# A graph layer's adjacency product on one core: whole steps against half steps, one PSUM set against two, engine loops against none

## The chip, the core and the metric

The kernel runs on one core of one Trainium2 chip. The metric is the device time of one execution in microseconds. The work is spread over five engines that run side by side and wait for each other through semaphores: TensorE (PE: weight loads and matmuls), ScalarE (ACT), VectorE (DVE), GpSimd (POOL) and SyncE (SP, which issues the DMAs here). Below, L563 is line 563 of the kernel.

## The reference, cut to what matters

```
h = item_feat @ W_item.T + b_item            # 10000 x 128
b = x @ W_user.T + b_user                    # 10000 x 128
y = x + relu(adj @ h + b)                    # adj: 10000 x 10000, float32
out = (y - mean(y)) / sqrt(var(y) + 1e-5)    # along the 128 of each row
```

Nearly all of the time goes into `adj @ h`: 400 MB of adjacency have to be read once from HBM.

## The kernel before, in words

**Tiling.** adj is handed over transposed (items in rows) and cut into five groups of 2000 users, each row padded to 2048 columns. A group is worked off in 80 steps; a step is one tile of 128 items by 2000 users, 8000 bytes per partition, 1000 KB. PE multiplies it by the tile's h (128 items x 128) and adds the product to four PSUM banks, `acc`, of 512, 512, 512 and 464 users. 77 steps are full tiles of adj. One (X_STEP) is x transposed, multiplied by W_user, which adds the user term. One (TAIL_STEP) is the last 32 items, and the last step has 112 items.

**Precision.** Each float32 operand is split into `hi`, rounded to the matmul's own format, and `lo`, what is left. The product is h_hi x hi + h_lo x hi + h_hi x lo, so 3 x 4 banks = 12 matmuls a full step. Every loaded tile thus goes through three engines:

- SP loads it to slot j of `raw` (L171; in the last two blocks L198),
- ACT copies it to slot j of `hi`, which rounds (`round_tile`, L268),
- DVE writes `lo = raw - hi` (`subtract_step`, L387),
- PE multiplies (`multiply_step`, L563).

`raw`, `hi` and `lo` have SLOTS = 4 slots each, one step per slot. SP waits for `lo_ready` of the step four before, since DVE is the last to read raw; ACT waits for the landing and for `step_done` of the step four before, DVE for `hi_ready`, and PE for `hi_ready` ahead of its first eight matmuls and for `lo_ready` ahead of the last four.

**Group 0** also makes h: per four steps PE multiplies a batch of four item tiles into `aux`, the second PSUM tensor (L558), DVE adds the bias (`add_bias`, L415), ACT rounds it (L296) and DVE subtracts (L423). Items come in chunks of 16 tiles through `stage` (`load_items`, L166).

**Between two groups.** The last step is done bank by bank: ACT rounds, DVE subtracts and PE multiplies each bank by itself, and ACT takes the relu of a finished bank from `acc` to `relu` (L302, all four in a row ahead of the next group's second rounding). `acc` is the only set, so the next group's first step (`multiply_first_step`, L566 to L575) waits for lo of the whole step and for each bank's relu. POOL adds the residual x (`res`, L257). Before step 4 PE transposes all four banks of `res` into `aux` (L616). DVE takes the statistics in blocks 2 and 3 (L431), merges them in blocks 4 and 5 and makes the scales in blocks 6 and 7; ACT normalises in blocks 8 and 9 (L316). SP stores the group's output ahead of block 11 (step 44) in two DMAs: 15 x 128 rows of 512 bytes (L204) and the remaining 80 rows (L207).

**Loops.** Only group 0's PE code is written out. PE has one `Fori` over groups 1 to 4. ACT, DVE and SP have one over these groups too, and inside it others over blocks of four steps (SP: L228 and L232). The order of each engine's instructions is the order in which its function is written.

**The end.** After the last group POOL adds the residual of banks 0 and 3 and DVE that of banks 1 and 2; statistics, scales and outputs follow in two halves.

Of the kernel before, what the change touches and what calls it, by code (L numbers as in the profile page):

```python
# [20 lines left out]
WIDTH = [min(BANK, GROUP_USERS - n * BANK) for n in range(BANKS)]  # L40

# [4 lines left out]
H_TILES = TILES + 1  # L46

STEPS = TILES + 2
COUNTED = STEPS - 1
SLOTS = 4  # L50
BLOCKS = STEPS // SLOTS
GROUP_START = 0
FIRST_GROUP = 0
FIRST_BATCH = 0
SPECIAL = BLOCKS - 2
TAIL_SLOT, X_SLOT = 1, 2
TAIL_STEP, X_STEP = SPECIAL * SLOTS + TAIL_SLOT, SPECIAL * SLOTS + X_SLOT
# [12 lines left out]

# [4 lines left out]
STATS_BLOCKS = (2, 3)  # L75
MERGE_BLOCKS = (4, 5)
RSTD_BLOCKS = (6, 7)
NORM_BLOCKS = (8, 9)
WOVEN = 10
STORE_BLOCK = 11  # L80


def build(nc, adj_T, x_T, item_T, w_item_T, w_user_T, b_item, b_user, out):
    ctx = ExitStack()
    with ctx:
# [5 lines left out]

        raw = sb("raw", [P, SLOTS, GROUP_USERS])
        hi = sb("hi", [P, SLOTS, GROUP_USERS], F32R)
        lo = sb("lo", [P, SLOTS, GROUP_USERS], F32R)
# [30 lines left out]
        raw_loaded = [sem(f"raw_loaded{j}") for j in range(SLOTS)]  # L125
# [32 lines left out]
        def banks():  # L158
            return [(n, slice(n * BANK, n * BANK + WIDTH[n])) for n in range(BANKS)]


        @block.sync
        def _(sp):
# [5 lines left out]
            def load(g, b, j):  # L169
                row = g * ITEMS + b * (SLOTS * P) + j * P  # L170
                sp.dma_start(raw[:, j, :], adj_T[bass.ds(row, P), 0:GROUP_USERS]).then_inc(raw_loaded[j], 16)  # L171

            def load_start(g):

                for j in range(SLOTS - 1):
                    sp.wait_ge(lo_ready, g * COUNTED + (j - SLOTS + 2))
                    load(g, GROUP_START, j)
                sp.wait_ge(last_lo_ready, g * BANKS)
                load(g, GROUP_START, SLOTS - 1)

            def load_block(g, b):
                for j in range(SLOTS):
                    sp.wait_ge(lo_ready, g * COUNTED + b * SLOTS + (j - SLOTS + 1))
                    load(g, b, j)

            def load_last_blocks(g):
                for k in range(SPECIAL * SLOTS, STEPS):
                    j = k % SLOTS
                    sp.wait_ge(lo_ready, g * COUNTED + (k - SLOTS + 1))
                    if k == X_STEP:  # L190
                        source, rows = x_T[bass.ds(g * P, P), 0:GROUP_USERS], P
                    elif k == TAIL_STEP:
                        source, rows = adj_T[bass.ds(g * ITEMS + (ITEMS - TAIL), TAIL), 0:GROUP_USERS], TAIL
                    else:
                        rows = SHORT if k == LAST_STEP else P
                        first = (k if k < TAIL_STEP else k - 2) * P
                        source = adj_T[bass.ds(g * ITEMS + first, rows), 0:GROUP_USERS]
                    sp.dma_start(raw[0:rows, j, :], source).then_inc(raw_loaded[j], 16)  # L198

            def store(e, first, end):  # L200

                whole = min(end, SUBS - 1)
                rows = out[bass.ds(e * GROUP_USERS + first * P, (whole - first) * P), :]
                sp.dma_start(rows.rearrange("(s p) c -> p s c", p=P), norm[:, first:whole, :]  # L204
                             ).then_inc(out_stored, 16)
                if whole < end:
                    sp.dma_start(out[bass.ds(e * GROUP_USERS + whole * P, SUB_USERS[whole]), :],  # L207
                                 norm[0:SUB_USERS[whole], whole, :]).then_inc(out_stored, 16)


            sp.dma_start(stage[:, 0, 0:BATCH * P], item_T[:, 0:BATCH * P]).then_inc(item_first_loaded, 16)
            load(FIRST_GROUP, 0, 0)
            load_items(0, skip=BATCH)
            for j in range(1, SLOTS):
                load(FIRST_GROUP, 0, j)
            load_items(1)
            for c in range(2, CHUNKS):
                with sp.Fori(1 if c == 2 else 4 * (c - 2), 4 * (c - 1)) as b:
                    load_block(0, b)
                sp.wait_ge(h_psum_done, 4 * (c - 1))  # L220
                load_items(c)
            with sp.Fori(4 * (CHUNKS - 2), SPECIAL) as b:
                load_block(0, b)
            load_last_blocks(0)

            with sp.Fori(1, GROUPS) as g:
                load_start(g)
                with sp.Fori(1, STORE_BLOCK) as b:  # L228
                    load_block(g, b)
                sp.wait_ge(normed, g * 2)  # L230
                store(g - 1, 0, SUBS)
                with sp.Fori(STORE_BLOCK, SPECIAL) as b:  # L232
                    load_block(g, b)
                load_last_blocks(g)

            e = GROUPS - 1
            for half in range(2):
                sp.wait_ge(normed, e * 2 + half + 1)
                if half == 1:
                    sp.wait_ge(normed_too, 1)  # L240
                store(e, half * HALF_SUBS, (half + 1) * HALF_SUBS)
            sp.wait_ge(out_stored, 32 * e + 16 * 3)


        @block.gpsimd
        def _(pool):
# [6 lines left out]

            def add_residual(e, of_banks):
                for n, cols in of_banks:
                    pool.wait_ge(relu_done, e * BANKS + n + 1)
                    pool.tensor_tensor(res[:, cols], relu[:, cols], res[:, cols], ALU.add).then_inc(y_ready, 1)  # L257

            with pool.Fori(1, GROUPS) as g:
                add_residual(g - 1, banks())  # L260
            add_residual(GROUPS - 1, (banks()[0], banks()[-1]))


        @block.scalar
        def _(act):
            def round_tile(g, b, j, rows=P):
                act.wait_ge(raw_loaded[j], g * (16 * BLOCKS) + b * 16 + 16)
                act.activation(hi[0:rows, j, :], raw[0:rows, j, :], ACT.Copy).then_inc(hi_ready, 1)  # L268

            def round_step(g, b, j, rows=P):  # L270

                act.wait_ge(step_done, g * COUNTED + b * SLOTS + (j - SLOTS + 1))
                round_tile(g, b, j, rows)

            def round_special_block(g, between=lambda: None):
                round_step(g, SPECIAL, 0)
                round_step(g, SPECIAL, TAIL_SLOT, rows=TAIL)
                between()

# [5 lines left out]
            def round_last_block(g):  # L285
                for j in range(LAST_SLOT):
                    round_step(g, BLOCKS - 1, j)
# [395 lines left out]
```

## Time and profile before

| | us |
|---|---|
| median of 3 runs | 1190.15 |
| lowest, highest | 1180.06, 1193.64 |
| profiled execution: span from first to last instruction | 1175.1 |
| profiled execution: its own time | not told apart from the runs; their median is 15.05 above the span |
| PE, DVE, ACT busy in the span | 1125.3, 959.1, 811.5 |

The profile is of one execution. Its times are microseconds from the first instruction. PE is the matmuls, PEld the weight loads beside them; a name such as `lo<-raw,hi` says what an instruction writes and reads. "Idle before" is what the engine did nothing in just ahead of a group of instructions, with what ended it. The DMA share is the mean busy share of the core's 16 DMA engines.

### The profile page before, as it was taken

Reading aid. Unit: us, or ns where it says so; the run is one execution under the profiler, and the core shown is the slowest. Engines: PE = TensorE matmul, PEld = TensorE weight load, DVE = VectorE, ACT = ScalarE, POOL = GpSimd, SP = SyncE. Lnnn points to the kernel's source line nnn. Section 1 sums busy time; section 2 is a strip of 40 time slices with the busy share of each in tenths; the row PEclk is TensorE's granted clock in tenths of the full one; section 3 lists DMA queues with packets and bytes.
Section 4 is the critical chain, followed back from the end, with each engine's and each line's share of the span. In section 5 each row is a group of like instructions: output and inputs, shape, how many; then the busy total and the mean of one; then the engine's idle time right before and its main releaser. Section 6 shows DMA issues by size and latency. Waiting matters only on the chain.

```text
span 1175.1 us, 14913 instructions
## 1 busy us (share of the span) xinstructions
PE 1125.3 (96%) x4998; PEld 920.2 (78%) x4998; DVE 959.1 (82%) x689; ACT 811.5 (69%) x551; POOL 35.1 (3%) x26
## 2 busy tenths in 40 slices
PE   6999999999999999999999999999999799999995
PEld 5888888878877778788778878888777688887784
DVE  5898888978877789887778889888687888877796
ACT  5676666766786677766857786677666766766684
POOL 0000000010000000200000011000000300000000
PEclk9999999999999999999999999999999999999998
DMA  9999999889999999999999999999999999999993
GB/s 358 403 380 394 355 373 345 325 318 361 377 347 349 362 382 362 359 349 353 345 370 380 389 361 338 357 360 359 372 362 346 354 353 354 350 352 373 365 368 114
DMA packets 68481, 416.40 MB, mean 354 GB/s; under 512 B 6752, under 2 KB 17008, under 8 KB 68048
## 3 DMA queue, kind: packets, MB, share of 16 engines
q1 hardware_dynamic: 68080, 415.44, 93.2%
q8 instruction: 44, 0.72, 0.2%
q0 software_dynamic: 64, 0.07, 0.1%
q10 hardware_dynamic: 288, 0.13, 0.0%
q14 instruction: 5, 0.04, 0.0%
HBM read 410.49 MB, written 5.12 MB: 354 GB/s over the span
## 4 chain that ended last, share of the span: by engine, by line
DMA 34%; PE 31%; DVE 15%; ACT 12%; issue 5%; SPq 3%; ACTq 0%; POOL 0%; DVEq 0%; POOLq 0%
DMA raw<-adj_T 33%; PE acc L563 30%; DVE lo L387 13%; ACT hi L268 10%; SPq L207 2%; PE aux L558 1%; ACT stage L316 1%; DVE hi L396 1%; DMA b_user_col<-b_user 1%; SPq L171 1%; DVE stats L431 0%; DVE hi L395 0%; SPq L204 0%; ACT stage L302 0%; DVE res L469 0%
## 5 line engine op out<-in xcount | busy, mean ns | idle before, releaser
L387 DVE TENSOR_TENSOR lo<-raw,hi 128x2000 fp32r<-128x2000 f32 x390 | 876.3, 2257 | 194.5 <-ACT hi L268 191.8
L268 ACT ACTIVATE hi<-raw 128x2000 fp32r<-128x2000 f32 (+1 forms) x395 | 738.7, 1878 | 329.8 <-DMA raw<-adj_T 280.6
L563 PE MATMUL acc<-hi,h_hi 128*128 128x512 f32 (+1 forms) x1580 | 432.0, 392 | 19.7 <-issue 9.1
L563 PE MATMUL acc<-lo,h_hi 128*128 128x512 f32 (+1 forms) x1580 | 431.0, 391 | 5.8 <-DVE lo L387 5.6
L563 PE MATMUL acc<-hi,h_lo 128*128 128x512 f32 (+1 forms) x1580 | 428.2, 389 | 0.0
L563 PEld LDWEIGHTS acc<-hi,h_hi 128*128 128x128 f32 x1580 | 294.5, 189 | 86.7 <-ACT hi L268 15.8
L563 PEld LDWEIGHTS acc<-lo,h_hi 128*128 128x128 f32 x1580 | 295.1, 188 | 77.1 <-DVE lo L387 17.9
L563 PEld LDWEIGHTS acc<-hi,h_lo 128*128 128x128 f32 x1580 | 297.4, 188 | 61.5
L257 POOL TENSOR_TENSOR res<-stage,res 128x512 f32<-128x512 f32 (+1 forms) x18 | 33.2, 1880 | 1125.8 <-ACT stage L302 1125.8
L558 PE MATMUL aux<-w_item,stage 128*128 128x128 f32 x158 | 23.5, 298 | 8.8 <-DMA w_user<-w_user_T 5.8
L558 PEld LDWEIGHTS aux<-w_item,stage 128*128 128x128 f32 x158 | 22.8, 212 | 10.2 <-DMA w_user<-w_user_T 5.8
L316 ACT ACTIVATE stage<-aux,shift,rstd 128x128 f32<-128x128 f32 x76 | 27.5, 471 | 2.6 <-DVE shift L462 2.6
L302 ACT ACTIVATE stage<-acc,b_user_col 128x512 f32<-128x512 f32 (+1 forms) x20 | 13.3, 678 | 7.4 <-PE acc L563 7.2
L431 DVE BATCH_NORM_STATS2 stats<-aux 128x6 f32<-128x128 f32 x80 | 16.8, 280 | 0.0
L291 ACT ACTIVATE hi<-raw 112x512 fp32r<-112x512 f32 (+1 forms) x20 | 10.8, 610 | 5.2 <-DMA raw<-adj_T 5.2
L423 DVE TENSOR_TENSOR h_lo<-h_sum,h_hi 128x512 f32 (+2 forms) x20 | 13.6, 678 | 0.7 <-ACT h_hi L296 0.7
L415 DVE TENSOR_TENSOR h_sum<-aux,b_item_all 128x512 f32<-128x512 f32 (+1 forms) x20 | 13.5, 677 | 0.5 <-PE aux L558 0.5
L296 ACT ACTIVATE h_hi<-h_sum 128x512 f32 (+2 forms) x20 | 12.1, 607 | 1.0 <-DVE h_sum L415 1.0
L407 DVE TENSOR_TENSOR lo<-raw,hi 112x512 fp32r<-112x512 f32 (+1 forms) x20 | 12.2, 672 | 0.0
L396 DVE TENSOR_TENSOR hi<-raw,hi 32x2000 fp32r<-32x2000 f32 x5 | 11.2, 2231 | 0.1
L616 PE MATMUL aux<-ident,res 128*128 128x128 f32 x80 | 10.1, 275 | 0.5 <-POOL res L257 0.4
L616 PEld LDWEIGHTS aux<-ident,res 128*128 128x128 f32 x80 | 8.8, 139 | 1.9 <-POOL res L257 1.1
(29 smaller groups left out, 52.2 us busy)
## 6 DMA issues: line engine op xcount, KB each, us to landing
raw<-adj_T SPq DMA_DIRECT2D x385, 1000.0 KB, 6.9
raw<-x_T SPq DMA_DIRECT2D x5, 1000.0 KB, 4.8
raw<-adj_T SPq DMA_DIRECT2D x5, 875.0 KB, 5.9
out<-stage SPq DMA_DIRECT2D x4, 960.0 KB, 8.2
stage<-item_T SPq DMA_DIRECT2D x3, 1024.0 KB, 8.7
raw<-adj_T SPq DMA_DIRECT2D x5, 250.0 KB, 4.5
stage<-item_T SPq DMA_DIRECT2D x1, 960.0 KB, 8.8
stage<-item_T SPq DMA_DIRECT2D x1, 768.0 KB, 9.1
```

The costliest lines, as they stand in the source:

```text
L207: sp.dma_start(out[bass.ds(e * GROUP_USERS + whole * P, SUB_USERS[whole]), :], norm[0:SUB_USERS[whole], whole, :]).then_inc(out_stored, 16)
L257: pool.tensor_tensor(res[:, cols], relu[:, cols], res[:, cols], ALU.add).then_inc(y_ready, 1)
L268: act.activation(hi[0:rows, j, :], raw[0:rows, j, :], ACT.Copy).then_inc(hi_ready, 1)
L316: done = act.activation(norm[0:users, s, :], aux[0:users, n, col:col + HID], ACT.Identity, bias=shift[0:users, s:s + 1], scale=rstd[0:user ...
L387: dve.tensor_tensor(lo[0:rows, j, :], raw[0:rows, j, :], hi[0:rows, j, :].bitcast(F32), ALU.subtract).then_inc(lo_ready, 1)
L396: dve.tensor_tensor(hi[TAIL:2 * TAIL, TAIL_SLOT, :], raw[0:TAIL, TAIL_SLOT, :], rounded, ALU.subtract).then_inc(lo_ready, 1)
L415: dve.tensor_tensor(h_sum[:, 0:tiles * HID].rearrange("p (t c) -> p t c", c=HID), aux[:, bank, 0:tiles * HID].rearrange("p (t c) -> p t c" ...
L423: dve.tensor_tensor(h_lo[part].rearrange("p t c -> p (t c)"), h_sum[:, 0:tiles * HID], h_hi[part].rearrange("p t c -> p (t c)").bitcast(F3 ...
L431: done = dve.bn_stats(stats[0:users, s, :], aux[0:users, n, col:col + HID])
L558: done = pe.matmul(aux[:, q % 2, (t % BATCH) * HID:(t % BATCH + 1) * HID], stage[:, chunk % 2, at:at + P], w_item[:, :], start=True, stop= ...
L563: return pe.matmul(acc[:, n, 0:WIDTH[n]], weights, moving[0:rows, j, n * BANK:n * BANK + WIDTH[n]], start=start, stop=stop)
L616: done = pe.transpose(aux[0:users, n, col:col + HID], res[:, s * P:s * P + users], ident[:, :])
```

## The change

- A step is loaded, rounded, subtracted and multiplied in two pieces, of 1024 and 976 users (two PSUM banks each). `raw`, `hi` and `lo` have eight slots of 1024 columns each, so each takes the bytes that it took. Pieces are numbered through, u = (g * 80 + k) * 2 + h, and go to slot u % 8. SP waits for `lo_ready` of the piece eight before, ACT for `piece_done` of it.
- A full step's 12 matmuls come as 6 and 6: two banks with h_hi x hi, two with h_lo x hi, two with h_hi x lo.
- `acc` has two sets of four banks, and group g uses set g % 2. `aux` is gone: h goes to two banks of set 1 in group 0, and the transposes go into the banks of the group that they belong to. A group's first step is a step like others.
- No engine has a loop: all five groups are written out on all engines.
- What belongs to the group before is spread: relu of one bank each at steps 3 to 6 (ACT), residual at 4 to 7 (now DVE; POOL has it only for banks 0 and 3 of the last group), transposes of one bank each at 8 to 11, statistics at 11 to 14, merges at 15 and 16, the root at 19, the scale for all 16 rows of users at once in six parts at 20 to 25, one normalisation a step from 28 on, the store ahead of step 52.
- The last step is rounded and subtracted in two pieces instead of four banks. The tail step's second copy of hi is made by ACT, not DVE.

The diff, cut to its core:

```diff
-SLOTS = 4
-BLOCKS = STEPS // SLOTS
+PIECES = 2
+PIECE_BANKS = BANKS // PIECES
+PIECE = PIECE_BANKS * BANK
+RAW_SLOTS, HI_SLOTS, LO_SLOTS = 8, 8, 8
+RELU_AT, ADD_AT, TRANSPOSE_AT, STATS_AT, MERGE_AT = 3, 4, 8, 11, 15
+ROOT_AT, SCALE_AT, NORM_AT, STORE_AT = 19, 20, 28, 52
...
-        raw = sb("raw", [P, SLOTS, GROUP_USERS])
+        raw = sb("raw", [P, RAW_SLOTS, PIECE])
...
-        acc = ctx.enter_context(nc.psum_tensor("acc", [P, BANKS, BANK], F32))
-        aux = ctx.enter_context(nc.psum_tensor("aux", [P, BANKS, BANK], F32))
+        acc = ctx.enter_context(nc.psum_tensor("acc", [P, 2, BANKS, BANK], F32))
...
+            def load_piece(g, k, h):
+                u = (g * STEPS + k) * PIECES + h
...
+                if u >= RAW_SLOTS:
+                    sp.wait_ge(lo_ready, u - RAW_SLOTS + 1)
+                sp.dma_start(raw[0:rows, u % RAW_SLOTS, 0:PIECE_WIDTH[h]], source
+                             ).then_inc(raw_loaded[u % RAW_SLOTS], 16)
...
+            def round_piece(g, k, h):
+                u, width = (g * STEPS + k) * PIECES + h, PIECE_WIDTH[h]
+                act.wait_ge(raw_loaded[u % RAW_SLOTS], 16 * (u // RAW_SLOTS + 1))
+                if u >= HI_SLOTS:
+                    act.wait_ge(piece_done, u - HI_SLOTS + 1)
...
+                act.activation(target[0:rows, :], source[0:rows, :], ACT.Copy).then_inc(hi_ready, 1)
...
-            with act.Fori(1, GROUPS) as g:
+            for g in range(1, GROUPS):
...
+                for k in range(STEPS):
+                    if k in range(RELU_AT, RELU_AT + BANKS):
+                        take_relu(e, k - RELU_AT)
...
+            def subtract_piece(g, k, h):
...
+                dve.wait_ge(hi_ready, u + 1)
...
+                if u >= LO_SLOTS:
+                    dve.wait_ge(piece_done, u - LO_SLOTS + 1)
...
+                    subtract_step(g, k)
+                    if k in range(ADD_AT, ADD_AT + BANKS):
+                        add_residual(e, k - ADD_AT)
...
-            def multiply_first_step(g):
-
-                pe.wait_ge(lo_ready, g * COUNTED + 1)
-                for n in range(BANKS):
-                    if g is not FIRST_GROUP:
-                        pe.wait_ge(relu_done, g * BANKS + (n - BANKS + 1))
...
+            def multiply_piece(g, k, h):
...
+                pe.wait_ge(hi_ready, u + 1)
...
+                for n, cols in mine:
+                    pe.matmul(acc[:, g % 2, n, 0:WIDTH[n]], h_hi[:, tile, :], rounded[:, cols],
+                              start=k == 0, stop=False)
...
-            with pe.Fori(1, GROUPS) as g:
-                multiply_first_step(g)
-                for k in range(1, LAST_STEP):
-                    if k == SLOTS:
-                        transpose_banks(g - 1)
+            for g in range(1, GROUPS):
+                if g >= 2:
+                    pe.wait_ge(normed, g - 1)
+                for k in range(LAST_STEP):
+                    if k in range(TRANSPOSE_AT, TRANSPOSE_AT + BANKS):
+                        pe.wait_ge(y_ready, (g - 1) * BANKS + k - TRANSPOSE_AT + 1)
+                        transpose_bank(g - 1, k - TRANSPOSE_AT)
```

**PE where a group begins, before.** The last bank of a group's last step (464 users), the branch into the loop over the groups, and the first step, bank by bank:

```order
L563 MATMUL acc<-hi,h_hi 128x464
L563 MATMUL acc<-hi,h_lo 128x464
L563 MATMUL acc<-lo,h_hi 128x464
L639 UNCONDITIONAL_BRANCH
L639 ISA
L571 ISA
L563 MATMUL acc<-hi,h_hi 128x512
L563 MATMUL acc<-hi,h_lo 128x512
L563 MATMUL acc<-lo,h_hi 128x512
L571 REGISTER_ALU
```

After, at the same place: the last bank again, then the two pieces of step 0.

```order
L512 MATMUL acc<-hi,h_hi 128x464
L513 MATMUL acc<-hi,h_lo 128x464
L514 MATMUL acc<-lo,h_hi 128x464
L490 MATMUL acc<-hi,h_hi 128x512 x2
L493 MATMUL acc<-hi,h_lo 128x512 x2
L497 MATMUL acc<-lo,h_hi 128x512 x2
L490 MATMUL acc<-hi,h_hi 128x512
L490 MATMUL acc<-hi,h_hi 128x464
L493 MATMUL acc<-hi,h_lo 128x512
L493 MATMUL acc<-hi,h_lo 128x464
```

The branch and the register work for the waits are gone, and the first step has the order of every other step; the matmuls are the same twelve.

**SP around a group's store, before.** The end of a block's loads, the loop's branch, the two store DMAs, and the next loop:

```order
L171 ISA
L171 DMA raw<-adj_T 128x2000
L228 REGISTER_ALU
L228 COMPARE_AND_BRANCH
L230 REGISTER_ALU
L204 ISA
L204 DMA out<-stage 128x15x128
L207 ISA
L207 DMA out<-stage 80x128
L232 UNCONDITIONAL_BRANCH
L232 ISA
L171 ISA
```

After:

```order
L167 DMA raw<-adj_T 128x1024 [waits lo_ready]
L167 DMA raw<-adj_T 128x976 [waits lo_ready]
L173 DMA out<-stage 128x15x128 [waits normed]
L177 DMA out<-stage 80x128
L167 DMA raw<-adj_T 128x1024 [waits lo_ready]
```

The store stands between loads as it did, eight steps later in the group, and each load of a step is now two.

## Rows read from the trace of the kernel before

**Rows 1.** The page: engines' busy us and share; the load queue's packets, MB, share.

```profile
PE 1125.3 (96%) x4998; PEld 920.2 (78%) x4998; DVE 959.1 (82%) x689; ACT 811.5 (69%) x551; POOL 35.1 (3%) x26
...
q1 hardware_dynamic: 68080, 415.44, 93.2%
```

**Rows 2.** Busy time by stretch: groups 0 to 4, each to its last matmul.

```profile
core 0: us, PE busy (x) PEld busy (x) DVE busy (x) ACT busy (x) POOL busy (x), PEclk, DMA share, GB/s
16.00:247.00 231.00, 231.00 (x1088) 194.16 (x1089) 200.53 (x121) 162.17 (x108) 1.50 (x2) 1.00 0.97 373
247.00:475.00 228.00, 221.81 (x967) 178.27 (x965) 186.01 (x128) 159.78 (x107) 5.06 (x4) 1.00 0.94 356
475.00:702.00 227.00, 220.36 (x968) 179.60 (x968) 186.74 (x128) 159.84 (x106) 7.20 (x5) 1.00 0.96 362
702.00:931.50 229.50, 222.44 (x968) 180.23 (x968) 186.29 (x128) 160.03 (x107) 7.54 (x5) 0.99 0.96 356
931.50:1160.00 228.50, 221.38 (x969) 181.01 (x968) 186.03 (x129) 157.76 (x106) 10.34 (x5) 0.99 0.91 347
```

**Rows 3.** The chain in order of time, 16 to 52 us: start, us, what.

```profile
27.07 0.89 PE aux L558 x8
27.96 10.87 PE acc L563 x48
```

**Rows 4.** The chain from 590 to 660 us: shares by line, then one piece.

```profile
by line: DMA raw<-adj_T 62.8%; DVE lo L387 19.3%; ACT hi L268 16.2%; SPq L207 7.1%; issue 1.7%; SPq L171 1.4%; SPq L204 0.6%; SPq L232 0.2%
...
605.84 7.85 DMA raw<-adj_T
```

**Rows 5.** Waits from 247 to 1160 us: us in total, times, longest.

```profile
ACT hi L268 <- DMA raw<-adj_T: 247.9, 253, 3.8
...
ACT hi L268 <- PE acc L563: 16.9, 16, 2.7
...
PE acc L563 <- issue: 9.1, 3, 4.1
```

**Rows 6.** DMA issues: count, KB each, median us from issue to landing.

```profile
raw<-adj_T SPq DMA_DIRECT2D x385, 1000.0 KB, 6.9
...
raw<-adj_T SPq DMA_DIRECT2D x5, 250.0 KB, 4.5
```

**Rows 7.** Timeline: start, us, engine, line, operation, tiles, count, idle before.

```profile
15.98 0.47 PE L563 MATMUL acc<-hi,h_hi 128*128 128x512 f32 x1 [1.33 <-DVE lo L387]
...
488.31 1.91 PE L616 MATMUL aux<-ident,res 128*128 128x128 f32 x16
...
603.91 1.88 ACT L268 ACTIVATE hi<-raw 128x2000 fp32r<-128x2000 f32 x1 [0.59 <-DMA raw<-adj_T]
606.33 1.88 ACT L268 ACTIVATE hi<-raw 128x2000 fp32r<-128x2000 f32 x1 [0.54 <-DMA raw<-adj_T]
...
704.79 0.63 PE L563 MATMUL acc<-hi,h_lo 128*128 128x512 f32 x1
705.22 0.63 PE L563 MATMUL acc<-lo,h_hi 128*128 128x512 f32 x1
```

**Rows 8.** Busy time in the 10 us around the third group's start.

```profile
702.00:712.00 10.00, 7.71 (x27) 6.30 (x28) 7.55 (x3) 7.82 (x6) 6.32 (x4) 0.83 0.81 294
```

**Rows 9.** Groups by shape: busy us, mean ns, idle before and its releaser.

```profile
L387 DVE TENSOR_TENSOR lo<-raw,hi 128x2000 fp32r<-128x2000 f32 x390 | 876.3, 2257 | 194.5 <-ACT hi L268 191.8
L268 ACT ACTIVATE hi<-raw 128x2000 fp32r<-128x2000 f32 x390 | 729.8, 1878 | 329.0 <-DMA raw<-adj_T 280.6 <-PE acc L563 47.7
...
L407 DVE TENSOR_TENSOR lo<-raw,hi 112x512 fp32r<-112x512 f32 x15 | 9.4, 685 | 0.0
...
L291 ACT ACTIVATE hi<-raw 112x512 fp32r<-112x512 f32 x15 | 8.4, 621 | 5.2 <-DMA raw<-adj_T 5.2
```

**Rows 10.** SP's issues of loads (L171) and of the store's second part (L207): ns min/median/max.

```profile
L171 SPq DMA_DIRECT2D raw<-adj_T x360: 328/333/587, 1.2 to 1125.9; - x180
...
L207 SPq DMA_DIRECT2D out<-stage x5: 622/4953/7533, 359.7 to 1171.4; - x5
```

More of the change, by code:

```diff
@@ L181, in load_block, with load @@
[L181 to L198, printed above, removed]
+            def load(g, k):
+                for h in range(PIECES):
+                    load_piece(g, k, h)
@@ L200, in store @@
             def store(e, first, end):
                 whole = min(end, SUBS - 1)
-                rows = out[bass.ds(e * GROUP_USERS + first * P, (whole - first) * P), :]
+                rows = out[e * GROUP_USERS + first * P:e * GROUP_USERS + whole * P, :]
                 sp.dma_start(rows.rearrange("(s p) c -> p s c", p=P), norm[:, first:whole, :]
@@ L213, in _ @@
             load_items(0, skip=BATCH)
-            for j in range(1, SLOTS):
-                load(FIRST_GROUP, 0, j)
+            for k in range(1, 4):
+                load(0, k)
             load_items(1)
[L217 to L236, printed above, removed]
+            for k in range(4, STEPS):
+                if k % CHUNK == CHUNK - CHUNK_LEAD and k // CHUNK + 1 in range(2, CHUNKS):
+                    c = k // CHUNK + 1
+                    sp.wait_ge(h_psum_done, 4 * (c - 1))
+                    load_items(c)
+                load(0, k)
@@ L242, in _ @@
-            sp.wait_ge(out_stored, 32 * e + 16 * 3)
+                store(LAST, half * HALF_SUBS, (half + 1) * HALF_SUBS)
+            sp.wait_ge(out_stored, 32 * LAST + 16 * 3)
         @block.gpsimd
@@ L264, in _ @@
         @block.scalar
         def _(act):
[L266 to L278, printed above, removed]
-                act.wait_ge(raw_loaded[X_SLOT], g * (16 * BLOCKS) + 16 * (SPECIAL + 1))
-                act.activation(res[:, :], raw[:, X_SLOT, :], ACT.Copy)
-                round_step(g, SPECIAL, X_SLOT)
-                round_step(g, SPECIAL, LAST_SLOT)
@@ L411, in add_bias, with subtract_step @@
-            def add_bias(q, bank, tiles=BATCH):
-                if q is not FIRST_BATCH:
+            def subtract_step(g, k):
+                for h in range(PIECES):
+                    subtract_piece(g, k, h)
+            def subtract_piece(g, k, h):
+                u, width = (g * STEPS + k) * PIECES + h, PIECE_WIDTH[h]
+                dve.wait_ge(hi_ready, u + 1)
+                source, rounded = raw[:, u % RAW_SLOTS, 0:width], hi[:, u % HI_SLOTS, 0:width]
+                if k == TAIL_STEP:
+                    dve.tensor_tensor(rounded[TAIL:2 * TAIL, :], source[0:TAIL, :],
+                                      rounded[0:TAIL, :].bitcast(F32), ALU.subtract).then_inc(lo_ready, 1)
+                    return
+                if u >= LO_SLOTS:
+                    dve.wait_ge(piece_done, u - LO_SLOTS + 1)
+                rows = tile_rows(k)
+                dve.tensor_tensor(lo[0:rows, u % LO_SLOTS, 0:width], source[0:rows, :],
+                                  rounded[0:rows, :].bitcast(F32), ALU.subtract).then_inc(lo_ready, 1)
```

490 lines of the change are left out of this document (225 added, 265 removed).

## The prediction

> **What bounds the kernel now.** The page's busy line first [rows 1]: PE is busy for 96% of the span, DVE for 82%, ACT for 69%. Since the ends of matmuls are modelled, that 96% doesn't show that PE sets the pace, so the next view is the table of stretches, one per group of users [rows 2]. Group 0 takes 231 us; it multiplies h as well; groups 1 to 4 take 228.25 us each ((1160 - 247) / 4). The DMA share is 0.91 to 0.97 throughout, so DMA is close to full everywhere, and the question is who waits for whom.
>
> In group 0 the chain of waits lies wholly on PE [rows 3]: 48 matmuls of 512 or 464 columns (four steps) take 10.87 us, the four tiles of h that are multiplied between them (the profile counts each as two matmuls) 0.89 us, and the pieces follow each other without a hole, 11.76 us for four steps, or 2.94 a step. One matmul costs 10.87 / 48 = 0.2265 us, one step without h 2.72 us.
>
> In groups 1 to 4 the chain looks different [rows 4]: landing of a load (7.9 us in the piece shown), ACT's rounding (1.88 us), DVE's subtraction (2.26 us) [rows 9], then the same slot's next load is issued and the loop begins again. The waits say the same [rows 5]: ACT waits 247.9 us for DMA in these groups and only 16.9 us for PE. With four slots a slot comes round once in four steps. At PE's pace that is 4 x 2.72 = 10.9 us; rounding, subtraction and some 0.25 us of issue and semaphores take 4.4 of them and leave a load 6.5 us from issue to landing. Its median is 6.9 us [rows 6]: 4.4 + 6.9 = 11.3 us, 2.83 a step. The measured mean of these groups is 228.25 us over 79.3 step equivalents (78 full steps and a last one of 12 matmuls, a tail step of 4), 2.88. So groups 1 to 4 are bound by the recycling of raw, not by PE.
>
> What PE alone would need for such a group: 952 matmuls x 0.2265 = 215.6, plus 16 transposes at some 0.12 (1.91 us for 16 [rows 7]) = 1.9, in all 217.5 us. Four groups hold 4 x (228.25 - 217.5) = 43 us that no longer waiting could return. Part of these 43 us stands at the three backward branches of PE's loop over the groups: 9.1 us of "issue" in three waits, the longest 4.1 [rows 5]. After the one at 704 us the matmuls start 0.43 us apart (704.79, 705.22) instead of 0.23 [rows 7]; the granted clock of the 10 us around it is 0.83 [rows 8], which is a third of that time at 1.2 GHz instead of 2.4, and costs another 1.7 us.
>
> **The change part by part.**
>
> *Half pieces, eight slots.* The bytes in raw are the same, but a slot is held for less time by ACT and DVE. Their new durations are not in the trace; a straight line through the 2000 and the 512 wide rows gives them [rows 9]. ACT: (1878 - 621) / 1488 = 0.845 ns an element and 188 ns fixed, so 1053 and 1013 ns, 2.07 a step instead of 1.88. DVE: 1.056 and 144, so 1226 and 1175 ns, 2.40 instead of 2.26. In a group DVE then has 79 x 2.40 = 190 us, ACT 79 x 2.07 = 164 us, both below 217.5 and hidden beside PE. In group 0 DVE adds two operations on h of 512 columns per four steps, 2 x 0.685 / 4 = 0.34: 2.74 of the 2.94 a step, still hidden, with 0.2 in hand; if that cover went, group 0 would lose what exceeds 2.94 eighty times.
>
> The slot is now busy for 1.05 + 1.23 + 0.25 = 2.5 us beside its load, so at PE's pace a load may take 10.9 - 2.5 = 8.4 us instead of 6.5, and 8.4 / 10.9 of raw's 4.1 MB, 3.2 MB, are in flight instead of 6.9 / 11.3 of them, 2.5 MB. How long does a half load take? Bounds: 4.5 us (the 250 KB load) and 6.9 us (the whole one) [rows 6]; either is under 8.4. More in flight raises it until DMA is full. A full DMA's rate follows from the table: 356, 362, 356 and 347 GB/s at shares of 0.94, 0.96, 0.96 and 0.91 [rows 2], so 371 to 381 GB/s at a share of 1, mean 377. A group moves 78 x 1000 + 875 + 250 + 1000 KB of output = 80,125 KB = 82.05 MB. At 377 GB/s this is 217.6 us, exactly PE's 217.5. Two equal resources with limited buffers between them don't both reach 100%; I take 371 GB/s, the lower of these rates, for the group: 221 us. The bounds are 217.5 (never waits for DMA) and 230 (357 GB/s, the present mean). I choose near the low end because raw and lo together can now hold eight steps ahead of PE, and group 0, where PE was slower than DMA, shows not one wait in its chain.
>
> *790 issues instead of 395.* SP takes 0.33 us for an issue [rows 10], two a step 0.66 of 2.72 us. Hidden; were it not, it would be 0.33 a step.
>
> *Two PSUM sets.* The first step of a group no longer waits for lo and for each relu; ACT takes the four relus one per step at steps 3 to 6. That, with no branch, removes the boundary hole. It isn't added on top: it is part of the 43 us.
>
> *Residual on DVE.* Four additions a group of some 0.69 us (the 512 wide row [rows 9]), 2.8 us. DVE's statistics and scales are unchanged work: its present 186 us a group [rows 2] less 79 x 2.26 leaves 7.5. Together 190 + 7.5 + 2.8 = 200 of 217.5: hidden. In steps 4 to 7 DVE needs 2.40 + 0.69 = 3.1 us a step and falls behind by 0.4 each, against a stock of up to four steps in lo.
>
> *The store.* SP is held for up to 7.5 us (median 4.95) at the second store DMA [rows 10] and issues no load meanwhile. It stays. What covers it is PE's stock of up to four steps, 10.9 us. If half of that stock is there when it comes, 2 to 3 us a group show, for which 221 has room.
>
> *Start and end.* PE's first step waited 1.33 us for lo of 2000 columns and began at 15.98 [rows 7]; now it waits for hi of 1024 alone. The gain lies between 0 and 1.3 us; I take 1.2. The end, from the last matmul (1160.0, the end of the last stretch [rows 2]) to 1175.1, keeps its order and its 15.1 us.
>
> *Sum.* 14.8 (start) + 230.6 (group 0, as now) + 4 x 221 + 15.1 = 1144.5 us of span, against 1175.1. The profiled execution isn't told beside its span, but the median of the runs, 1190.15, lies 15.05 us above it. I keep this distance: 1159.6, rounded 1160.
>
> **A rule against the change.** The loads of a group land 2.42 us apart (ACT's starts at 603.91 and 606.33, each of which waited for its load) [rows 7] while a load takes 6.9 us in the median [rows 6], so what a load costs beside its bytes is overlapped. The Trainium skill, page "DMA: Bandwidth & Descriptors", sections "Anatomy of one DMA" and "Bandwidth", says that a DMA has about 2.0 us fixed and that one should batch to 1 MiB or more; halves of 0.5 MB break it. Taken one after another (estimate by that page) two halves cost 2 x 3.2 us a step against 4.35 for a whole one; the 2.42 us spacing is below even the latter, so the trace doesn't bear out the serial reading, and the sum goes without it.
>
> **Rivals.**
>
> *S, slower: DMA pays per load.* Place: the 16 DMA engines, all groups. The 93.2% of q1 [rows 1] are 1095 us for 415.44 MB, 2.70 us per 1.024 MB step. If cutting a load in two costs the engines an extra x per step, DMA needs 2.70 + x. No row shows x. At most it is a whole load's time over again, 2.7 us, if nothing of that goes by bytes; the least is 0 (halves carry the same bytes, and a gain would need rows that gain by being cut). I take 0 in the forecast, by the 2.42 us spacing, in which no room for a fixed cost over 0.3 is left against the 2.70 mean. It decides against PE from x = 0.02, and the kernel is slower than before from x = 0.18. For S: a quarter-size load takes 4.5 us to land against 6.9, so time doesn't follow bytes. Against: that is latency, and it overlaps. Price at x = 0.27: 2.97 a step, 4 x 79.3 x 0.09 = 29 us more, and 2 us more in group 0: 1221 us. Chance 0.13.
>
> *B, no change: the DMA share stays at 0.95.* The loads still come in bunches, and each full group keeps 228; only boundaries that lie on PE's path and the start return something, some 5 us: 1185 us. For it: loads already overlap two or three deep without filling the DMA. Chance 0.17.
>
> *P, faster still: PE alone binds.* 4 x 217.5 instead of 4 x 221: 1146 us. For it: group 0. The same Trainium skill page (section "SWDGE vs HWDGE vs iDMA") gives 408.7 GB/s for loads of 4 KiB rows; by that figure alone DMA would never bind. Chance 0.20. My forecast keeps 0.50.
>
> **How the numbers follow.** Faster by over 1% (about what a measurement of this kernel can tell from no change) is the forecast and P: 0.70. Within 1% is B: 0.17. Slower is S: 0.13. The low end, 1140, is P less a few us for a start that gains more; the high end, 1204, takes in B and the milder half of S (x about 0.2).
>
> **What would show it.** Right: the chain lies mostly on PE in groups 1 to 4; their stretches are 218 to 224 us with a DMA share of 0.97 or more in the faster ones and over 366 GB/s; no issue wait and no clock below 1.00 at a boundary; ACT waits for PE, not for DMA. ACT's halves take about 1.05 and DVE's 1.2 us. Wrong: q1's share times the span clearly over 1095 us (then S); or a share still near 0.95 with ACT waiting over 200 us for DMA (then B); or DVE's lo as the last wait before PE, which would mean that the added work on DVE binds.

## The result, and the profile after

| | before | changed |
|---|---|---|
| median of the runs, us | 1190.37 (4 runs, 1180.06 to 1193.64) | 1121.67 (4 runs, 1121.33 to 1122.04) |
| ratio | | 0.9453, 95% interval 0.9389 to 0.9517 |
| span of the profiled execution, us | 1175.1 | 1119.7 |
| its own time, us | not known | 1121.53 |

The change saves 5.5%, twice what was forecast (1160), and lies below the range (1140 to 1204). Rival P, "PE alone binds", is what happened.

The page, where [rows 1] stood before:

```profile
PE 1097.5 (98%) x4998; PEld 922.2 (82%) x4998; DVE 996.5 (89%) x1061; ACT 894.9 (80%) x947; POOL 4.7 (0%) x10
...
q1 hardware_dynamic: 125120, 415.47, 97.6%
...
PE 97%; DMA 1%; DVE 1%; ACT 1%; SPq 0%; issue 0%; ACTq 0%
```

DVE and ACT are busier (their fixed cost is paid twice a step), and the chain, the third row, is 97% PE; before it was 34% DMA and 31% PE. The load queue has nearly twice the packets, yet its time is 0.976 x 1119.7 = 1093 us against 0.932 x 1175.1 = 1095. That doesn't show that cutting a load is free, since the two kernels differ in more than the loads: run e3 below, which is the changed kernel with whole loads, has 0.955 x 1119.5 = 1069 us.

The table of stretches, one a group, as in [rows 2]:

```profile
core 0: us, PE busy (x) PEld busy (x) DVE busy (x) ACT busy (x) POOL busy (x), PEclk, DMA share, GB/s
15.00:244.30 229.30, 229.30 (x1090) 194.31 (x1089) 209.87 (x201) 178.59 (x188) 0.00 (x0) 1.00 0.99 375
244.30:459.40 215.10, 215.10 (x970) 180.40 (x969) 195.92 (x204) 178.57 (x187) 0.00 (x0) 1.00 1.01 384
459.40:674.40 215.00, 215.00 (x969) 180.29 (x968) 194.85 (x203) 176.91 (x186) 0.00 (x0) 1.00 1.00 382
674.40:889.50 215.10, 215.10 (x970) 180.38 (x969) 195.49 (x204) 177.65 (x187) 0.00 (x0) 1.00 1.01 383
889.50:1104.60 215.10, 215.10 (x969) 180.05 (x967) 188.71 (x198) 172.53 (x182) 1.21 (x1) 1.00 0.96 364
```

Four groups of 215.1 us instead of 228.25, equal to a tenth of a microsecond, PE busy for the whole of each, the granted clock 1.00. In groups 1 to 3 DMA moves 382 to 384 GB/s, more than the 371 at which the forecast had it stop (the last group has no loads for a next one to make ahead).

Waits from 244 to 1104 us, as in [rows 5]:

```profile
ACT hi L237 <- PE acc L497: 98.1, 324, 0.8
DVE lo L334 <- ACT hi L237: 58.4, 185, 2.1
ACT hi L237 <- DMA raw<-adj_T: 43.4, 108, 2.3
```

ACT now waits mostly for PE, and for DMA only 43.4 us instead of 247.9. No engine makes PE wait in this stretch. A half load lands after 6.5 us, hardly sooner than a whole one did:

```profile
raw<-adj_T SPq DMA_DIRECT2D x385, 512.0 KB, 6.5
raw<-adj_T SPq DMA_DIRECT2D x385, 488.0 KB, 6.6
```

The new shapes cost what the straight line gave (forecast 1053, 1013, 1226 and 1175 ns), in the groups by shape:

```profile
L334 DVE TENSOR_TENSOR lo<-raw,hi 128x1024 fp32r<-128x1024 f32 x390 | 476.2, 1221 | 72.7 <-ACT hi L237 64.3
L334 DVE TENSOR_TENSOR lo<-raw,hi 128x976 fp32r<-128x976 f32 x390 | 457.2, 1172 | 15.9 <-ACT hi L237 5.8
L237 ACT ACTIVATE hi<-raw 128x1024 fp32r<-128x1024 f32 x390 | 413.2, 1059 | 113.8 <-PE acc L497 70.9 <-DMA raw<-adj_T 41.7 <-issue 0.3
...
L237 ACT ACTIVATE hi<-raw 128x976 fp32r<-128x976 f32 x390 | 398.3, 1021 | 79.5 <-PE acc L497 60.1 <-DMA raw<-adj_T 9.7
```

The timeline of PE at a group boundary, where the kernel before had waits of up to 4.1 us:

```profile
459.00 0.37 PE L514 MATMUL acc<-lo,h_hi 112*128 112x464 f32 x1
459.20 0.63 PE L490 MATMUL acc<-hi,h_hi 128*128 128x512 f32 x2
459.67 0.62 PE L493 MATMUL acc<-hi,h_lo 128*128 128x512 f32 x2
```

The next group's first matmul starts 0.20 us after the last one's start, like any other.

### The profile page after: what moved, and what is told of

It is laid out like the page before. It is cut to its first block, busy times and chain, and to the rows that moved or that the text cites. A ratio compares the mean times of both kernels' runs of the same rounds, so it can differ in the third digit from the quotient of the medians.

```text
span 1119.7 us, 14499 instructions
## 1 busy us (share of the span) xinstructions
PE 1097.5 (98%) x4998; PEld 922.2 (82%) x4998; DVE 996.5 (89%) x1061; ACT 894.9 (80%) x947; POOL 4.7 (0%) x10
## 4 chain that ended last, share of the span: by engine, by line
PE 97%; DMA 1%; DVE 1%; ACT 1%; SPq 0%; issue 0%; ACTq 0%
PE acc L493 32%; PE acc L490 31%; PE acc L497 31%; PE acc L467 2%; DMA stage<-item_T 1%; PE acc L520 1%; PE acc L484 0%; ACT stage L261 0%; PE acc L514 0%; PE acc L512 0%; PE acc L513 0%; DVE stats L363 0%; DVE res L357 0%; ACT stage L251 0%; SPq L167 0%; DVE moments L369 0%
## 5 line engine op out<-in xcount | busy, mean ns | idle before, releaser
L334 DVE TENSOR_TENSOR lo<-raw,hi 128x1024 fp32r<-128x1024 f32 (+2 forms) x790 | 927.1, 1197 | 89.1 <-ACT hi L237 70.6
L237 ACT ACTIVATE hi<-raw 128x1024 fp32r<-128x1024 f32 (+2 forms) x790 | 817.3, 1040 | 199.2 <-PE acc L497 131.6
L493 PE MATMUL acc<-hi,h_lo 128*128 128x512 f32 (+1 forms) x1560 | 480.6, 389 | 0.0
L490 PE MATMUL acc<-hi,h_hi 128*128 128x512 f32 (+1 forms) x1560 | 479.2, 388 | 0.0
L497 PE MATMUL acc<-lo,h_hi 128*128 128x512 f32 (+1 forms) x1560 | 473.4, 384 | 0.0
L261 ACT ACTIVATE stage<-acc,shift,rstd 128x128 f32<-128x128 f32 x76 | 32.5, 443 | 2.6 <-DVE shift L395 2.6
L467 PE MATMUL acc<-w_item,stage 128*128 128x128 f32 x158 | 23.5, 299 | 9.6 <-DMA w_user<-w_user_T 5.4
L467 PEld LDWEIGHTS acc<-w_item,stage 128*128 128x128 f32 x158 | 22.8, 212 | 11.0 <-DMA w_user<-w_user_T 5.4
L363 DVE BATCH_NORM_STATS2 stats<-acc 128x6 f32<-128x128 f32 x80 | 17.5, 281 | 0.0
L231 ACT ACTIVATE hi<-raw 32x1024 fp32r<-32x1024 f32 (+1 forms) x10 | 10.4, 1037 | 1.2 <-PE acc L497 1.1
L232 ACT ACTIVATE hi<-raw 32x1024 fp32r<-32x1024 f32 (+1 forms) x10 | 10.4, 1039 | 0.1
```

Source lines behind the costliest of these rows:

```text
L237: act.activation(target[0:rows, :], source[0:rows, :], ACT.Copy).then_inc(hi_ready, 1)
L261: return act.activation(norm[0:users, s, :], acc[0:users, e % 2, n, col:col + HID], ACT.Identity, bias=shift[0:users, s:s + 1], scale=rstd ...
L334: dve.tensor_tensor(lo[0:rows, u % LO_SLOTS, 0:width], source[0:rows, :], rounded[0:rows, :].bitcast(F32), ALU.subtract).then_inc(lo_ready, 1)
L363: done = dve.bn_stats(stats[0:users, s, :], acc[0:users, e % 2, n, col:col + HID])
L467: done = pe.matmul(acc[:, 1, q % 2, (t % BATCH) * HID:(t % BATCH + 1) * HID], stage[:, chunk % 2, at:at + P], w_item[:, :], start=True, st ...
L490: pe.matmul(acc[:, g % 2, n, 0:WIDTH[n]], h_hi[:, tile, :], rounded[:, cols], start=k == 0, stop=False)
```

## The experiments

Three theories stand against each other: R, the recycling of raw; L, the loops; T, the two PSUM sets and the spread epilogue (what is done for the group before). W (work in halves) and H (loads in halves) ask in which way the halves act. Each run's ratio is to the kernel before, measured beside it. Groups are the mean time of groups 1 to 4 between their last matmuls; in the kernel before 228.3 us, in the changed one 215.1.

| run | median us | ratio to before (95%) | groups us |
|---|---|---|---|
| f1, before without loops | 1184.11 | 0.9977 (0.9936 to 1.0017) | 228.9 |
| e1, whole steps | 1169.96 | 0.9831 (0.9765 to 0.9897) | 227.7 |
| e9, e1 in pair order | 1165.41 | 0.9834 (0.9763 to 0.9905) | 224.9 |
| e7, e1 with split loads | 1202.95 | 1.0145 (1.0118 to 1.0172) | 233.3 |
| e10, e1 with five raw slots | 1129.97 | 0.9539 (0.9494 to 0.9585) | 216.8 |
| e12, e10 in pair order | 1122.89 | 0.9507 (0.9455 to 0.9559) | 215.1 |
| e3, whole loads, half work | 1122.57 | 0.9488 (0.9446 to 0.9530) | 215.2 |
| e5, seven raw slots | 1122.58 | 0.9464 (0.9387 to 0.9541) | 215.5 |
| e6, six raw slots | 1196.77 | 1.0078 (1.0038 to 1.0118) | 229.2 |
| e8, four slots in hi and lo | 1136.96 | 0.9589 (0.9511 to 0.9667) | 218.0 |
| e4, one-set boundary | 1134.63 | 0.9569 (0.9491 to 0.9647) | 218.4 |
| e11, quarter steps | 1142.66 | 0.9644 (0.9597 to 0.9691) | 219.9 |

**The loops: f1_before_no_loops.** All 13 loops of the kernel before, on every engine:

```diff
-            with pe.Fori(1, GROUPS) as g:
+            for g in range(1, GROUPS):
```

> The kernel before with every engine loop written out and nothing else changed. Theory R (the recycling of raw sets the pace: a slot is away for a load of about 6.9 us, rounding 1.88, subtraction 2.26 and 0.25, four steps per round): groups 1 to 4 keep 2.83 to 2.88 us a step, only the boundary holes go, 1165 to 1183 us. Rival L (the branches and the instruction fetches behind them are what the change removed): the time falls most of the way, to 1120 to 1140 us. The third part, PSUM sets and the spread of the epilogue, predicts nothing here.

Measured 1184.11 us, 1 us above R's range, and the interval of the ratio holds 1: even the few us that R had given the loops aren't there. Waits in groups 1 to 4:

```profile
ACT hi L268 <- DMA raw<-adj_T: 251.0, 256, 3.6
...
ACT hi L268 <- PE acc L563: 11.4, 10, 3.5
PE acc L563 <- DVE lo L387: 9.4, 30, 1.3
```

The "issue" waits of 9.1 us ahead of PE's groups are gone and ACT waits for DMA as before (251.0 against 247.9). L falls. The holes at the branches were real, but lay beside the recycling of raw, which had the last word. What the loops would cost in a kernel that PE binds, no run tests.

PE at the first group boundary of this run, which still has one PSUM set:

```profile
248.19 0.37 PE L563 MATMUL acc<-lo,h_hi 112*128 112x464 f32 x1
248.40 0.40 PE L563 MATMUL acc<-hi,h_hi 128*128 128x512 f32 x1
```

There is no hole, and none at the second and the fourth; only the third has one, a wait of 1.25 us for DVE's lo. So the holes of PE at the boundaries of the kernel before came with the branches, and one PSUM set, with a wait for each bank's relu, did not by itself make them.

**Whole steps: e1_whole_steps.**

```diff
-PIECES = 2
+PIECES = 1
...
-RAW_SLOTS, HI_SLOTS, LO_SLOTS = 8, 8, 8
+RAW_SLOTS, HI_SLOTS, LO_SLOTS = 4, 4, 4
```

With whole steps the matmuls come in fours of banks again, as in the kernel before.

> The changed kernel with one piece of 2000 users per step and four slots of each kind (same bytes), still without loops and with two PSUM sets. Theory R: a slot is held for 4.4 us beside its load again, 2.8 us a step in groups 1 to 4, 1155 to 1175 us, ACT waiting over 150 us for DMA. Rivals L (loops) and T (two PSUM sets, epilogue spread out): within 8 us of the changed kernel, 1122 to 1130 us.

Measured 1169.96, in R's range. The waits, in groups 1 to 4:

```profile
ACT hi L237 <- DMA raw<-adj_T: 259.8, 289, 4.7
```

Undoing the halves, and the order of the matmuls with them, gives back 48 us of the 69 and brings the wait for DMA back. Against f1 14 us remain gained, by the spread of both kernels' runs give or take some 10: that is what the sets, the spread epilogue and the residual's move to DVE are worth together in a kernel that waits for loads.

**Five slots, nothing halved: e10_whole_steps_raw5.** The edit is on e1:

```diff
-RAW_SLOTS, HI_SLOTS, LO_SLOTS = 4, 4, 4
+RAW_SLOTS, HI_SLOTS, LO_SLOTS = 5, 4, 3
```

> e1_whole_steps (whole steps of 2000 users, whole loads, no loops, two PSUM sets) with five slots in raw, four in hi and three in lo: as many bytes in all as before. Theory R: five steps a round at 2.72 are 13.6 us, less 4.4 held, and leave a load 9.2 us against 6.9: no longer late, PE sets the pace, 1122 to 1140 us, though nothing is halved. Rival W (halving the work is what counts, by shorter instructions and finer waits): stays near e1_whole_steps, 1160 to 1175 us. Three slots in lo may cost a little, as four halves in hi and lo did (15 us).

Measured 1129.97: 40 us come back without halving anything. W falls. Waits in groups 1 to 4:

```profile
ACT hi L237 <- PE acc L497: 178.6, 240, 1.3
DVE lo L334 <- PE acc L497: 100.5, 217, 0.9
ACT hi L237 <- DMA raw<-adj_T: 36.7, 46, 2.9
```

A fifth slot has changed ACT's partner from DMA to PE. Three slots in lo let DVE wait for PE 100 us, and this costs nothing, since PE itself waits for nobody. Its groups 1 to 4 take 867.2 us, all of it PE busy; in e1 they take 910.8, of which PE is busy for 888.6 at a granted clock of 0.99. Waiting for loads thus costs e1 22 us of PE idle and about as much again in PE's busy time, of which the lower clock is a part.

**Loads against work: e3_whole_loads_half_work and e7_whole_steps_split_loads.** e3 loads whole steps, e7 (on e1) splits only the loads:

```diff
 # e3, on the changed kernel
...
-                    sp.wait_ge(lo_ready, u - RAW_SLOTS + 1)
+                    sp.wait_ge(lo_ready, u - RAW_SLOTS + 2)
...
+                at = u % RAW_SLOTS
+                sp.dma_start(raw[0:rows, at:at + 2, :].rearrange("p s c -> p (s c)")[:, 0:GROUP_USERS], source
...
 # e7, on e1
...
+                for part in (slice(0, 1024), slice(1024, GROUP_USERS)):
+                    sp.dma_start(raw[0:rows, u % RAW_SLOTS, part], source[:, part]
+                                 ).then_inc(raw_loaded[u % RAW_SLOTS], 16)
...
```

> The changed kernel with loads of whole steps (2000 columns into two neighbouring slots, freed when both halves are subtracted), while ACT, DVE and PE keep their halves. Theory R: the pair is held for 1.05 + 1.05 + 1.2 + 0.25 = 3.5 us beside its load of 6.9, 10.4 us against 4 x 2.69 = 10.8: just in time, 1122 to 1135 us. Rival H (half loads are what counts): back near e1, 1155 to 1175 us.

> e1_whole_steps with each load issued as two DMAs of 1024 and 976 columns into the same slot; rounding, subtraction and multiplying stay whole. Theory R: the slot is held just as long, so within 1% of e1_whole_steps. Rival S of the prediction (DMA pays x per extra load): slower than e1 by 79.3 x 4 times x, 29 us more at x = 0.09. Rival H (what gains is that half loads fill the DMA better, not that the slot comes free earlier): most of the gain is back, 1122 to 1135 us.

e3 equals the changed kernel (1122.57), so H falls: half loads bring nothing. Its ACT waits 166.4 us for DMA in groups 1 to 4, nearly four times as long as in the changed kernel, and PE doesn't wait at all. e7 is slower than e1 by 33 us, outside R's 1%. Its groups take 5.6 us more, 0.28 us a round of four steps (5.6 / 19.8), near SP's 0.33 us for the second issue, and its two loads show it:

```profile
raw<-adj_T SPq DMA_DIRECT2D x385, 512.0 KB, 5.4
raw<-adj_T SPq DMA_DIRECT2D x385, 488.0 KB, 6.8
```

The later half lands 6.8 us after its own issue, 0.33 us behind the first's. Over the loads of groups 1 to 4, a step takes 7.16 us in the mean from its first issue to its last landing, against 6.82 in e1: 0.34 us more a round, which fits what the groups lose. The size fits the second issue, but it isn't shown that nothing else adds to it: e7's load queue also has 0.962 x 1201.8 = 1156 us of time against 1104 in e1, 0.13 us more a step, and the prediction's rival S, an x per load, would do the same with x = 0.07. That group 0 slowed too (238.9 against 231.4 us) stays open.

**A dose: e5_raw7 and e6_raw6.**

```diff
-RAW_SLOTS, HI_SLOTS, LO_SLOTS = 8, 8, 8
+RAW_SLOTS, HI_SLOTS, LO_SLOTS = 7, 8, 8
```

> The changed kernel with seven slots in raw instead of eight. Theory R: 3.5 steps a round, 3.5 x 2.69 = 9.4 us, less 2.5 held, leaves a load 6.9 us against 6.5 measured: hardly late, 1122 to 1132 us. A rival for which raw's size does not matter expects 1122 too, so this is the first point of a dose.

> Six slots in raw. Theory R: 3 x 2.69 = 8.1 us less 2.5 leaves a load 5.6 us, under its 6 to 6.5 us: (2.5 + 6.1) / 3 = 2.87 a step in groups 1 to 4 and a little in group 0, 1150 to 1185 us. Rivals L and T: 1122 to 1130 us.

Seven slots cost 1 us, six cost 75. e6 lies 12 us above R's range. Its groups take 229.2 us, 2.89 a step, close to the 2.87 of R, but for a second reason as well: the granted clock is 0.98 in them, 4.6 us a group by that figure, and R's sum had no such term. Group 0 was expected to lose little and takes 243 us, 14 more than in the changed kernel; why isn't known. ACT's waits for DMA in groups 1 to 4, of e5:

```profile
ACT hi L237 <- DMA raw<-adj_T: 111.5, 256, 4.0
...
ACT hi L237 <- PE acc L497: 22.5, 66, 3.0
```

and of e6:

```profile
ACT hi L237 <- DMA raw<-adj_T: 186.1, 348, 4.7
...
PE acc L490 <- ACT hi L237: 13.9, 7, 3.7
```

With eight slots 43.4, with seven 111.5, with six 186.1 us: the wait grows with every slot taken away. With seven PE is idle for 0.7 us in these groups, with six for 27.

**The stock and the boundary: e8_hi_lo_4 and e4_one_set_boundary.**

```diff
 # e8
-RAW_SLOTS, HI_SLOTS, LO_SLOTS = 8, 8, 8
+RAW_SLOTS, HI_SLOTS, LO_SLOTS = 8, 4, 4
 # e4
-                    if k in range(RELU_AT, RELU_AT + BANKS):
-                        take_relu(e, k - RELU_AT)
+                    if k == 0:
+                        for n in range(BANKS):
+                            take_relu(e, n)
...
+                pe.wait_ge(relu_done, g * BANKS)
```

> The changed kernel with four slots each in hi and lo (two steps) and eight in raw. Theory R: the stock of rounded pieces ahead of PE does little, 1122 to 1135 us. Rival K (that stock, eight steps ahead with raw, is what carries PE over late loads): 1140 us or more.

> The changed kernel, but ACT takes all four relus of a group ahead of the next group's first rounding and PE waits for all of them before the next group, as one PSUM set would make it. Theory R: a hole of 1 to 3 us at each of four boundaries, 1124 to 1136 us. Rival T (the two sets are the main gain): 1140 us or more.

e8 misses R's range by 2 us and doesn't reach K's. Its loss has a place, the tail step (32 items). The chain there, and the 8 us around it:

```profile
441.94 1.06 ACT hi L231
...
445.13 0.77 ACT hi L232
...
447.00 1.04 ACT hi L237
...
449.89 1.19 DVE lo L334
...
444.00:452.00 8.00, 6.70 (x27) 4.32 (x26) 5.71 (x5) 7.96 (x10) 0.00 (x0) 1.00 0.88 311
```

PE's tail step has 4 matmuls, 0.9 us, while ACT has two copies for each half of it and two for each half of x (one of them to res) behind that. With two steps of stock PE is idle for 1.3 of these 8 us; in the changed kernel, with four steps, PE is busy for the whole of 442 to 452 us. Over groups 1 to 4 e8 is 11.7 us longer, of which PE is idle for 5.1.

e4 costs 13 us, in R's range. It is stricter than the kernel before, whose PE waits for the relu of one bank at a time and, as f1 shows, need not stop. PE at its second boundary:

```profile
462.04 0.37 PE L515 MATMUL acc<-lo,h_hi 112*128 112x464 f32 x1
...
464.18 0.74 PE L491 MATMUL acc<-hi,h_hi 128*128 128x512 f32 x2 [1.77 <-ACT hi L237]
464.71 1.05 PE L494 MATMUL acc<-hi,h_lo 128*128 128x512 f32 x2
465.57 1.05 PE L498 MATMUL acc<-lo,h_hi 128*128 128x512 f32 x2
```

A hole of 1.8 us, then pairs 0.86 us apart instead of 0.46: the clock at 1.2 GHz. The stretch's granted clock is 0.83:

```profile
460.00:470.00 10.00, 8.23 (x30) 6.37 (x29) 5.94 (x6) 9.56 (x12) 0.00 (x0) 0.83 0.60 212
```

Each of the four boundaries has this hole of 1.77 us; after the first the granted clock stays at 1.00 (245 to 255 us), after the other three it is 0.83. Four waits of 1.77 us are 7.1, and 0.83 in three stretches of 10 us another 5.1: 12 of the 13 us. That f1 and e1 lie 14 us apart is another thing, since f1 has almost no such holes; the likeness of the two numbers shows nothing.

**The order of the matmuls: e9_whole_steps_pair_order and e12_raw5_pair_order.**

```diff
-                for n, cols in mine:
+                for pair in (mine[:2], mine[2:]):
+                    for n, cols in pair:
...
```

> e1_whole_steps with the 12 matmuls of a step in the changed kernel's order: two banks with h_hi x hi, h_lo x hi, h_hi x lo, then the other two. Theory O (the order of the matmuls makes one 0.2244 us instead of 0.2265, by fewer same-weight matmuls in a row or otherwise): four steps of group 0 take 11.67 us instead of 11.77 and the run is 0 to 10 us faster than e1. Rival N (shorter ACT and DVE instructions beside PE make its matmuls faster): 11.77 us stays.

> e10_whole_steps_raw5 with the matmul order of e9: whole steps of 2000 users and whole loads, five slots in raw, four in hi, three in lo, two banks at a time. If recycling of raw (R) and the order of the matmuls (O) are all that the halves bring beyond the two PSUM sets, this equals the changed kernel without halving anything: groups of 215 us, 1119 to 1125 us. If the order's gain needs the halves, it stays at e10's 216.8 us a group and 1130 us. PE needs lo after 4 matmuls here instead of 8, which could cost waits with three slots in lo: then over 1130 us, with PE waiting for DVE.

On e1 the order can't be told from nothing by the time: the interval of either ratio holds the other, since PE isn't the bound. In group 0, where PE runs without a wait from 108 to 190 us, it shows as e9 expected: one batch of h comes 11.67 us after the one before (119.72 to 131.39), in e1 11.77. Rival N falls, since ACT's and DVE's instructions are the long ones in both:

```profile
119.72 1.05 PE L467 MATMUL acc<-w_item,stage 128*128 128x128 f32 x8
131.39 1.05 PE L467 MATMUL acc<-w_item,stage 128*128 128x128 f32 x8
```

Where PE is the bound all along, e12 against e10, it is 11.67 against 11.73, and 215.1 instead of 216.8 us in the mean group, 1.8 ns a matmul, 7 us in all. Groups 1 to 4 of e12:

```profile
244.40:1104.60 860.20, 860.20 (x3873) 720.29 (x3871) 737.52 (x487) 641.73 (x413) 0.63 (x1) 1.00 0.97 377
```

and the same of e10:

```profile
245.90:1113.10 867.20, 867.20 (x3872) 720.72 (x3871) 738.22 (x488) 642.71 (x413) 1.18 (x1) 1.00 0.97 374
```

e12 stands 1 us beside the changed kernel with nothing halved. The recycling of raw (40 us, e1 to e10) and the order of the matmuls (7 us, e10 to e12) are then all that the halves bring. What else the change has, e12 has too: written out loops, two sets, the spread epilogue.

**Quarters: e11_quarter_steps.** `PIECES = 4` and 16 slots of 512 columns each.

> The changed kernel with four pieces of one bank per step and 16 slots of 512 columns each. Theory R: a slot is held for 0.62 + 0.69 + 0.25 = 1.6 us beside its load, but PE sets the pace already, so no gain from that. DVE needs 4 x 0.61 = 2.44 us a step back to back, and 2.8 with h in group 0, still under PE's 2.69 and 2.92: 1118 to 1135 us. Rival D (fixed costs of four pieces make DVE or SP the bound): 1140 to 1180 us.

Measured 1142.66, above R's range and near the low end of D's. DVE is busy for 92% of the span and ACT for 89%:

```profile
PE 1114.2 (98%) x4998; PEld 922.6 (81%) x4998; DVE 1046.6 (92%) x1861; ACT 1020.1 (89%) x1767; POOL 4.8 (0%) x10
```

Groups take 219.9 us, 4.8 more. PE is idle for 4.1 us in all four together. Its matmuls go bank by bank here, and four steps of group 0 take 11.74 us against 11.67, which makes 1.4 us a group. The chain is 90% PE and 5% DMA, and the load queue has 1.009 x 1141.1 = 1151 us of time, so that DMA is a third candidate for the rest beside DVE and ACT; which of them it is, isn't shown. None of the runs beats the changed kernel beyond the spread; e3, e5 and e12 equal it.

## Why the prediction went wrong

**What bounds the kernel now: right.** The round of a slot (load + rounding + subtraction + 0.25 us) against the steps it has is the account by which e1, e10, e3 and e5 come out; e6 and e7 lose more than it gives. So the direction and the cause of the gain stand. What failed is what was put in the place of the old bound: the forecast let DMA bind the changed kernel at 371 GB/s, 221 us a group, and PE binds it, at 215.1. The sum was wrong in three terms; 38 us lie between forecast and result, and they hold 37 of them (the last one is group 0, which ends at 244.3 us where the sum had 245.4; its "230.6, as now" stands beside 231.0 in the rows):

- **The distance between span and run, 13 us.** "I keep this distance" of 15.05 us. It was no constant: the changed kernel's profiled execution took 1121.53 us for a span of 1119.7, and f1's 1181.33 for 1179.4, 1.8 and 1.9 us. The profiled execution of before was then a quick one of about 1177 us, and 13 us of the 15 were the spread of a kernel that waits for its loads (1.1% between its first runs; the changed one has 0.06%). The span's own forecast was 1144.5 against 1119.7.
- **DMA's ceiling, 14 us.** "I take 371 GB/s ... 221 us": the rates divided by the shares gave 371 to 381, mean 377, and that division was sound; in the changed kernel it gives 379 to 382 (384 at 1.01, 382 at 1.00, 383 at 1.01). What failed is the discount from 377 to 371. "Two equal resources with limited buffers between them don't both reach 100%" was a guess; PE reached 100% and the share 1.01. A share of 1 was also taken for the end of what DMA can do, and e11 shows 1.03. The bound of 217.5 should have been the term. Whether DMA was near its own limit stays open, since PE set the pace.
- **PE's own floor, 10 us.** "952 matmuls x 0.2265" assumed that the new order costs what the old one did; the step said "the matmuls are the same twelve". Four groups at 215.1 instead of 217.5: e12 against e10 gives 7 of these 10 us to the order. In the trace of the changed kernel 48 matmuls with their four h tiles take 11.67 us instead of 11.76. The other 3 us stay open: e10 has the old order and 11.73, e1 the same order and 11.77.

**Half pieces.** The durations were right to 1%. "More in flight raises it until DMA is full": a load took 6.5 us, inside the bounds and below the 8.4 that it may take. That half the work frees the slot sooner was in the prediction; that the halves of the loads add nothing to it was not, and e3 shows it.

**Issues, residual on DVE, store.** Hidden as forecast: no wait of PE in groups 1 to 4, DVE 189 to 196 us of the 200 named. The store's 2 to 3 us never showed.

**Two PSUM sets.** "It is part of the 43 us" is not borne out for the branches: f1 removes their holes and the time stays. The sets and the spread epilogue with them are the 14 us between f1 and e1, and how these divide isn't shown. No boundary of the changed kernel has a hole or a clock below 1.00, as forecast.

**Start and end.** PE's first step began at 15.1 us instead of 14.8, and the end took 15.1 as forecast.

**The rivals.** S: its sign was a time of q1 clearly over 1095 us, and it is 1093. But x isn't 0. Where only the loads differ, q1's time is 1093 us with halves and 1069 with whole loads (the changed kernel and e3), 0.06 us a step, and 1156 against 1104 (e7 and e1), 0.13. By the prediction's own threshold of 0.02 this should have let DMA bind; it didn't, and e3 is no faster than the changed kernel. So what the queue's time counts isn't all time that the kernel must wait. The rule of the Trainium skill (page "DMA: Bandwidth & Descriptors", section "Bandwidth") to batch to 1 MiB didn't decide here: 0.5 MB loads, five or so in flight, moved 384 GB/s, and whole loads made the kernel no faster. B: excluded, the groups take 215.1 us. P: right, and underweighted at 0.20, its price off by the same 13 and 10 us.

## What to carry to other kernels

Work out a ring buffer's round before looking at busy shares: slots times the pace of the bound engine, less the time that the slot is held after landing, is what a load may take; compare it with the measured landing time. If it is short, another slot or a shorter hold helps; here they came out the same (e12 and the changed kernel), while splitting the transfer alone made it worse (e7). When a wait is removed, put the next engine's whole floor into the sum, not a discount by feel, and never carry the gap between a single span and a median of other runs into a forecast.

## What the runs showed of the hardware

- The DMA share can pass 1, and what it moves per share falls with the size of the loads: 374 GB/s at 0.97 and 377 at 0.97 with whole steps (e10, e12), 384 at 1.01 with halves, 370 at 1.03 with quarters.
- Twice the loads of half the size took the load queue 1093 us instead of 1069 where PE is the bound (the changed kernel, e3), and 1156 instead of 1104 where the loads are (e7, e1). Only the second pair differs in the kernel's time.
- A half load landed after 6.5 us in the median, a whole one after 6.8 in the otherwise same kernel (e3).
- The same twelve matmuls cost 1.8 ns less each in pairs of banks than in fours (216.8 against 215.1 us for 952 matmuls and 16 transposes). Why isn't known.
- Loops on five engines cost nothing that could be measured in a kernel that waits for its loads (0.9977, 0.9936 to 1.0017), although the profile shows 9.1 us of issue waits at their branches, which go with the loops.
- A hole of 1.77 us in PE was followed by matmuls at half the pace for some microseconds (clock 0.83 over 10 us) at three boundaries of e4 and by none at the first, where the clock stayed at 1.00. In the kernel before it stayed at 1.00 after a hole of 2.7 us (475 to 485 us) and fell after one of 2.3 us (0.83 from 702 to 712).
